# Four-bank walks, swapped counting operands, and node phases run as pipelines of groups, in a graph network on one core

**Profile.** The page is one execution under the profiler, slowest core; times in us unless marked ns, Lnnn a source line. Parts: engine busy times, 40 slices in busy tenths (PEclk is TensorE's granted clock), DMA queues, the critical chain, the costliest instruction groups (busy, mean ns, idle before and its releaser), DMA issues. The chain is left out here.

```text
span 7430.4 us, 132511 instructions
## 1 busy us (share of the span) xinstructions
PE 5609.3 (75%) x18739; PEld 3277.1 (44%) x18740; DVE 4506.5 (61%) x11156; ACT 1488.6 (20%) x4734; POOL 4289.0 (58%) x4503
## 2 busy tenths in 40 slices
PE   6426666665548999999999459999977888888643
PEld 4325445554334555555555323333344444444433
DVE  5577666664347777777777355555555655555455
ACT  0000000001115666666666200000011000000111
POOL 0276666664556777777777567777744665666000
PEclk9768888788778999999899779999988998999876
DMA  0232222224665666666666766666634665556111
GB/s 35 62 97 81 78 78 84 84 82 131 196 192 173 192 193 190 193 191 194 192 193 193 232 185 184 183 184 183 188 115 117 181 174 159 168 165 172 32 59 64
DMA packets 703516, 1086.27 MB, mean 146 GB/s; under 512 B 105773, under 2 KB 538221, under 8 KB 703166
## 3 DMA queue, kind: packets, MB, share of 16 engines
q0 software_dynamic: 224144, 644.50, 29.5%
q1 hardware_dynamic: 479150, 439.58, 21.0%
HBM read 924.58 MB, written 159.74 MB: 146 GB/s over the span
## 5 line engine op out<-in xcount | busy, mean ns | idle before, releaser
L687 PE MATMUL p_acc<-p_rows,p_s 128*128 x5376 | 2278.8, 564 | 329.7 <-DVE sums L677 236.9
L687 PEld LDWEIGHTS p_acc<-p_rows,p_s 128*128 128x128 f32 x5376 | 1028.8, 204 | 1341.1 <-issue 1271.8
L677 DVE TENSOR_TENSOR sums<-sums,p_acc 128x512 f32 (+1 forms) x1344 | 801.7, 597 | 661.5 <-PE p_acc L687 538.0
L851 POOL DMA_INDIRECT p_rows<-tab_y,p_idx x782 | 824.0, 1054 | 436.5 <-issue 246.0
L1516 POOL DMA_INDIRECT p_rows<-tab_h,p_rows x782 | 761.2, 973 | 490.9 <-DMA p_rows<-tab_sorted 289.0
L1180 POOL DMA_INDIRECT sums<-tab_kv,p_idx x832 | 836.0, 1005 | 334.4 <-issue 209.7
L2126 POOL DMA_INDIRECT p_rows<-tab_h,p_idx x782 | 780.6, 998 | 332.8 <-issue 255.2
L1315 PE MATMUL p_d<-p_wd,p_ea 65*128 65x512 f32 x1664 | 959.1, 659 | 0.0
L1214 DVE TENSOR_TENSOR p_qk<-p_sq,sums 128x256 f32<-128x256 f32 x832 | 352.6, 424 | 361.5 <-DMA sums<-tab_kv,p_idx 187.0
L594 POOL DMA_INDIRECT tab_sorted<-sums,p_pidx x416 | 439.3, 1056 | 204.0 <-issue 195.3
L594 POOL DMA_INDIRECT tab_sorted<-sums,n_pidx x371 | 387.0, 1043 | 283.6 <-DMA sums<-in_e_rows 153.8
(11 more groups left out here) (465 smaller groups left out, 7326.1 us busy)
## 6 DMA issues: line engine op xcount, KB each, us to landing
sums<-in_e_rows SPq DMA_DIRECT2D x787, 129.0 KB
p_rows<-tab_sorted SPq DMA_DIRECT2D x391, 258.0 KB
p_rows<-in_e_rows SPq DMA_DIRECT2D x391, 256.0 KB
p_ea<-in_ea_t SPq DMA_DIRECT2D x832, 32.5 KB
sums<-tab_kv,p_idx POOLq DMA_INDIRECT x832
tab_kv<-sums SPq DMA_DIRECT2D x7, 1792.0 KB, 8.9
n_x<-tab_x SPq DMA_DIRECT2D x14, 896.0 KB, 6.4
p_rows<-tab_y,p_idx POOLq DMA_INDIRECT x782
```

What stands on the lines that cost most here:

```text
L677: self.nc.vector.tensor_tensor(sums, sums, self.acc_ps[s % self.banks][:, 0:self.width], ALU.add).then_inc(self.added, 1)
L687: last = self.nc.tensor.matmul(self.acc_ps[s % self.banks][:, 0:self.width], self.s_mat[:, s % self.slots, j, :], flat[:, bass.ds(slot * ( ...
L851: pool.indirect_dma_start(out=walk.rows[:, u, j, 0:D], out_offset=None, in_=k.tab_y, in_offset=bass.IndirectOffsetOnAxis(ap=idx[:, half, 2 ...
```

**Old kernel.**

| | before |
|---|---|
| time, median of 3 runs | 7430.97 us (7423.32 to 7431.12) |
| profiled execution, and its span | 7432.09 us, 7430.4 us |
| busy: PE / DVE / POOL / ACT | 75% / 61% / 58% / 20% |
| counts of destinations (53 to 255 us of the span) | 202 us |
| pass 0 (440 to 1748) | 1308 us |
| node phase 1 (1748 to 2212) | 464 us |
| node phase 2 (4108 to 4326) | 218 us |
| pass 2 with its lists (4326 to 5497) | 1171 us |
| node phase 3 (5497 to 5662) | 165 us |
| pass 3 (5662 to 6912), and rest of the rotations | 1250 us, 93 us |
| node phase 4 (7005 to 7430) | 425 us |
| from one group to the next in phase 4 (7183.18 to 7241.16) | 57.98 us |
| from one tile's product to the next in phase 4 (7217.57 to 7219.73) | 2.16 us |

**Computes.**

```python
edge_index = jnp.stack([src, dst]); edge_index_t = jnp.stack([src, dst], axis=1)
h = relu(_layernorm(x)); x = x + L0(h, W, edge_index)
h = relu(_layernorm(x)); x = x + L1(h, edge_index, edge_weight, edge_attr_64, ...)
h = relu(_layernorm(x)); x = x + L2(h, edge_attr_256, edge_index_t, ...)
h = relu(_layernorm(x)); x = x + L3(h, edge_weight, src, dst)
# L0: h = x @ W; out = segment_sum(h[src] * dinv[src] * dinv[dst], dst)
# L1: q,k,v = projections of layernorm(x); dk,dv = silu(edge_attr @ Wd.T + b)
#     attn = silu(sum(q[dst]*k[src]*dk)) * cutoff(edge_weight)
#     out = x + segment_sum(v[src]*dv*attn, dst) @ Wo.T + bo
# L2: msg_fwd  = [h[src], E] @ W_fwd.T + b_fwd,   summed by dst
#     msg_back = [h[dst], E] @ W_back.T + b_back, summed by src; divided by counts
#     out = layernorm(leaky_relu(agg) + h) * ln_w + ln_b
# L3: m = product of one plane rotation per edge (i=src, j=dst, angle=edge_weight); out = x @ m
```

**Change tried.** Walks: four banks instead of two, and the add of step s comes before the one-hot of step s + 4; ScalarE clears the sums; two steps share one word of the list. Counts: the two operands of the counting product change places. Rotations: `y` and `u` use a bank that was there already, one place later. Node phases 1 to 4: ScalarE's copy of the sums is gone, TensorE reads them in place; rows are loaded a group early; loads and stores of phases 1 and 2 go to ScalarE's queue; the adds of group g - 1 stand between the operations of group g; phase 4 multiplies by the inverse count after the leaky ReLU, and adds the forward part by an identity product. The bias `bo` moves from phase 1 to a product of phase 2.

```diff
-        self.nc.tensor.matmul(self.sum_ps[0:NODE_TILES, :], self.oh_high[:, b, :, t], self.oh_low[:, b, :, t],
+        self.nc.tensor.matmul(self.sum_ps[:, 0:NODE_TILES], self.oh_low[:, b, :, t], self.oh_high[:, b, :, t],
                                         start=False, stop=True, skip_group_check=True)
...
+    def zero(self, act, acc):
+        self.nc.scalar.copy(self.zero1[:, :], self.k.upper[:, 0:1]).then_inc(self.zero1_ready, 1)
+        act.wait_ge(self.zero1_ready, 1)
+        piece = acc.shape[1] // ZERO_PIECES
+        for n in range(ZERO_PIECES):
+            self.nc.scalar.copy(acc[:, n * piece:(n + 1) * piece], self.zero1[:, :].to_broadcast([P, piece])).then_inc(self.added, 1)
     def add(self, dve, acc, base, s, tile):
         dve.wait_ge(self.summed, base + (s + 2))
-        dve.wait_ge(self.added, base + (s + self.banks))
+        dve.wait_ge(self.added, base + (s + ZERO_PIECES))
     def sum(self, pe, base, s, pair):
-        pe.wait_ge(self.arrived, pair + 1)
+        if self.numbers_held:
+            pe.wait_ge(self.arrived, pair + 1)
         pe.wait_ge(self.s_ready, base + (s + 1))
-        pe.wait_ge(self.added, base + (s + 1))
...
                     _, tile = at(i * U, u)
-                    one_hot(i, u + PAIR_LEAD)
                     walk.add(dve, k.acc2, i * U, u, tile)
+                    one_hots(i, u + walk.banks)
...
-            if s not in held:
-                held[s] = eng.value_load(self.list[0:1, bass.ds(base + s, 1)], min_val=0,
-                                         max_val=((PAIRS - 1) << NODE_BITS) + NODE_TILES)
-            w = held[s]
-            pair, tile = w >> NODE_BITS, w & ((1 << NODE_BITS) - 1)
+            if s // 2 not in held:
+                held[s // 2] = eng.value_load(self.words[0:1, bass.ds((base + s // 2 * 2) // 2, 1)], min_val=0,
+                                              max_val=(((PAIRS - 1) << NODE_BITS) + NODE_TILES) * ((1 << 16) + 1))
+            w = held[s // 2] >> (16 * (s % 2))
+            pair, tile = (w >> NODE_BITS) & 511, w & ((1 << NODE_BITS) - 1)
...
-        self.y_ps, self.u_ps = ps(name + "y_ps", [P, D]), ps(name + "u_ps", [P, 2, D])
+        self.u_ps = self.v_ps[1]
+        self.y_ps = self.u_ps[:, 0, :]
...
 # node phase 1, SyncE
                 def _(g):
-                    sp.wait_ge(stored, g * 32)
-                    sp.dma_start(xg[:, :, :], tiles(k.x)[:, bass.ds(g * GROUP, GROUP), :]).then_inc(loaded, 16)
                     for n in range(per_group):
                         edges.load(nc, sp, k, g * per_group + n, n % EARLY_RING, g * EARLY_TURNS + n // EARLY_RING)
-                    sp.wait_ge(pb.used, g * GROUP + GROUP)
-                    sp.dma_start(tiles(k.tab_x)[:, bass.ds(g * GROUP, GROUP), :], xg[:, :, :]).then_inc(stored, 16)
-                    sp.dma_start(tiles(k.tab_kv)[:, bass.ds(g * GROUP, GROUP), :], kv[:, :, :]).then_inc(stored, 16)
...
 # node phase 4, ScalarE
+                act_project(nc, act, 0, pa, 4, turned_ps, turned_sb)
+                for g in range(GROUPS + 1):
+                    if g > 0:
+                        act_project(nc, act, g - 1, pb, 2, turned_ps, turned_sb)
+                    if g < GROUPS:
+                        act_root(nc, act, g, 0, 2, nb)
+                        act_root(nc, act, g, 1, 2, nb)
+                    if g + 1 < GROUPS:
+                        act.wait_ge(pb.product, g * GROUP)
+                        act_project(nc, act, g + 1, pa, 4, turned_ps, turned_sb)
...
 # node phase 4, SyncE
+                for g in range(GROUPS + 1):
+                    if g + 1 < GROUPS:
+                        sp.wait_ge(pa.turned, (g + 1) * GROUP)
+                        load(xs[g + 1], k.tab_x2, g + 1, x_in)
+                        sp.wait_ge(h_used, g)
+                        load(hs[(g + 1) % 2][:, :, :], k.tab_h, g + 1, h_in)
+                    if g + 2 < GROUPS:
+                        sp.wait_ge(pa.product, (g + 1) * GROUP)
+                        load(fs[g % 2][:, :, :], k.tab_f, g + 2, f_in)
+                    if g > 0:
+                        sp.wait_ge(pb.used, g * GROUP)
+                        sp.dma_start(tiles(k.out)[:, (g - 1) * GROUP:g * GROUP, :], xs[g - 1]).then_inc(stored, 16)
...
 # node phase 4, TensorE
+                back(0)
+                for g in range(GROUPS + 1):
+                    if g > 0:
+                        pe.wait_ge(pa.copied, min(g + 1, GROUPS) * GROUP)
+                        pe_project(nc, pe, k, g - 1, pb, zs[g - 1], 2, turned_ps, turned_sb, [(out_ps, k.rot_t)])
+                    if g + 1 < GROUPS:
                         pe.wait_ge(pb.copied, g * GROUP)
                         back(g + 1)
```

More of the change, by code:

```diff
@@ L262, in _ @@
                 counts.pe_tiles(pe, COUNT_GROUPS - 1, 0, 0, COUNT_TILES)
-                counts.pe_end(pe)
+                counts.pe_totals(pe)
 def walk_lists(nc, k, name, by_source=False):
@@ L508, in multiply @@
                 last = nc.tensor.matmul(out[:, u % out.shape[1], 0:width], turned_sb[:, u % 2, q * P:(q + 1) * P], w[:, q, :],
-                                        start=(q == 0), stop=(q == parts - 1))
+                                        start=(q == 0), stop=(q == parts - 1 and extra is None))
+        if extra is not None:
+            last = extra(u)
         last.then_inc(s.product, 1)
@@ L530, in act_project, with dve_norm @@
             last.then_inc(s.copied, 1)
-def dve_norm(nc, dve, link, g, n, per_group, sb, x, out):
+        if after is not None:
+            after(u)
+def dve_norm(nc, dve, link, g, n, per_group, sb, x, out, beside=None, out_free=None):
+    beside = beside or (lambda part: None)
     for u in range(GROUP):
@@ L568, in norm_buffers, with bank_done, group @@
     return b
+def bank_done(u):
+    return min(u // 2 * 2 + 2, GROUP)
+def group(ap, g, width=D, part=0):
+    size = GROUP * width
+    return ap[:, g * size + part * GROUP * D:g * size + part * GROUP * D + GROUP * D].rearrange("p (n d) -> p n d", d=D)
 def tiles(ap):
@@ L686, in sum @@
         for j in range(2):
-            last = self.nc.tensor.matmul(self.acc_ps[s % self.banks][:, 0:self.width], self.s_mat[:, s % self.slots, j, :],
+            last = self.nc.tensor.matmul(self.acc_ps[s % self.banks][:, 0:self.width], self.s_mat[:, s % self.banks, j, :],
                                          flat[:, bass.ds(slot * (2 * self.row) + j * self.row, self.width)],
@@ L828, in pass_0 @@
         idx = sb("p0_idx", [P, 2, 2 * PAIR_RING], I32)
-        walk = PairWalk(nc, k, sb, ps, sem, "p0_", D, D, banks=2)
+        walk = PairWalk(nc, k, sb, ps, sem, "p0_", D, D, numbers_held=True)
         rot = Rotation(nc, k, sb, ps, sem, "rm0_", k.spare)
@@ L868, in _, with one_hots @@
                 at, fresh = walk.entries(dve)
-                def one_hot(i, s):
+                def one_hots(i, s):
                     pair, _ = at(i * U, s)
[L872 to L878, removed]
+                    walk.one_hots(dve, i * U, s, pair, k.ids[:, 0, bass.ds(pair * 2, 2)].unsqueeze(2))
+                for s in range(walk.banks):
+                    one_hots(0, s)
                 def rank_part(i, u):
@@ L933, in _ @@
                 rot.dve_end(dve, BESIDE)
-                dve.wait_ge(walk.added, PAIR_STEPS + walk.banks)
+                dve.wait_ge(walk.added, PAIR_STEPS + ZERO_PIECES)
             @block.scalar
             def _(act):
+                walk.zero(act, k.acc)
                 rot.act_begin(act)
@@ L1025, in _, with load, roots @@
             def _(act):
[L1026 to L1035, removed]
+                def load(g):
+                    nc.scalar.dma_start(xs[g], tiles(k.x)[:, g * GROUP:(g + 1) * GROUP, :]).then_inc(loaded[g % 2], 16)
+                load(0)
+                act.sem_inc(pa.src_ready, GROUPS)
+                act.wait_ge(w0_in, 16)
+                act_project(nc, act, 0, pa, 2, turned_ps, turned_sb)
+                act.wait_ge(weights, 64)
+                for g in range(GROUPS + 1):
+                    if g + 1 < GROUPS:
+                        act.wait_ge(pa.turned, (g + 1) * GROUP)
+                        load(g + 1)
+                    def roots(u):
+                        if g < GROUPS and u in (3, 6):
+                            act_root(nc, act, g, u // 3 - 1, 2, nb)
+                    if g == 0:
+                        roots(3)
+                        roots(6)
+                    else:
+                        act.wait_ge(pb.src_ready, g)
+                        nc.scalar.dma_start(tiles(k.tab_x)[:, (g - 1) * GROUP:g * GROUP, :], xs[g - 1]).then_inc(x_stored, 16)
+                        act_project(nc, act, g - 1, pb, 2, turned_ps, zt_sb, lng, lnb, after=roots)
+                    if g + 1 < GROUPS:
+                        act_project(nc, act, g + 1, pa, 2, turned_ps, turned_sb)
+                    if g > 0:
+                        act.wait_ge(pb.used, g * GROUP)
```

(107 more changed lines are left out.)

311 lines of the change are left out of this document (156 added, 155 removed).

**Forecast.** Stages stand between barriers, so each gain counts fully, bounded by whatever then ends last in its stage. The stage gains sum to 445 us, giving 6985 us; range 6820 to 7150 us, chance 0.96 faster.

**After the run.** Change in run time: -6.9%.

The new kernel takes 6917.73 us (median of 4 runs, 6904.25 to 6927.03) against 7431.05 us: the ratio is 0.9308, with a 95% interval of 0.9286 to 0.9330.

The account below looks back on a forecast made before the run.

Parts of the forecast that it names:

- phase 4: Node phase 4: early loads remove VectorE's 15.00 us wait; ScalarE's roots leave about 45 us a group instead of 58; 85 less.
- phase 1: Node phase 1, 464 us: with transfers taken off SyncE, scatters about 1.4 us each, transfers filling over 0.8; 370 us, 95 less.
- first counting: First counting stage: swapped counting operands may shorten products if weight loads cost less per column than moving columns; 30 us less.
- pass 0: Pass 0, where VectorE is behind: four banks and half the list reads should give 40 us.
- pass 2: Pass 2: bound by TensorE, busy 1085 of 1171 us; swapping counting operands may shorten its 784 products; 60 us less.
- pass 3: Pass 3: TensorE and VectorE stop taking turns; four banks and half the list reads should give 90 us.
- danger: Passes 0 and 3: new orders add 0.5 us to each of 896 steps, 448 us; about 7730 us; slower 0.03.
- Phases 2 and 3: Node phases 2 and 3: together 45 us less.
- the next floor: Pass 2: after TensorE, GpSimd's 780.6 + 255.2 us is the next limit.

**Why the prediction was right, and where its steps were wrong.**

The forecast of 6985 us was 67 us above the 6917.73 us measured, inside its range. Every stage that it named got shorter, but it had the cause wrong in two of the passes, and a size wrong in several stages. The main cause of the 513 us is one that it did not count as a gain: the products of layer 3's rotations stand one place later in TensorE's order, worth 181 us. The rest lies mostly in the first counting (94 us), phase 4 (77) and phase 1 (65).

That the total came so near is partly luck: first counting and pass 0 gave 131 us more than forecast, phases 1 to 4 and pass 2 together 74 less, and pass 3 gave 94 for a forecast of 90 by another cause.

**Passes with rotations: right that they gain, wrong why.** The forecast put 90 us in pass 3 down to four banks and half the list reads. The stage lost 94 us, but not for that. With TensorE held to two banks again the kernel took 6930.6 us, 13 more, which is no more than scatter. With two banks, and the rotations' products y (made from the rotation matrix) and u (made from y, and added to that matrix) back at their old places, it took 7111.4 us. Passes 0 and 3 were then as long as before the change (1271 and 1220 us from first to last gather, against 1272 and 1218). This is the main cause, the largest single part of the gain: 181 us, measured with two banks, of the 201 us that the two passes gave. At its old place y stood right behind other rotation products, whose results VectorE takes before it updates the rotation matrix, and y needs that update. TensorE stood there 44.4 us in pass 3 and 64.9 in pass 0, the walk's sums behind it came late, and VectorE waited 87.7 and 77.5 us more for them. One place later the update is done, and this wait of TensorE's is gone in both passes. The forecast had named this move only as a danger.

Of the walk's own edits nothing is left in pass 3. Singly, two banks made it 5 us longer, and a list read in each step with the clearing on VectorE 25; the new order in a step had cost about as much. With the walk wholly as of old and only the rotations' places new it took 1137 us, against 1132 in the new kernel.

**Pass 0: mis-sized, 40 us against 107.** It needs two edits at once. With a list read in each step, and clearing, back on VectorE, pass 0 took 1255 us in place of 1168; with the rotations' old places on two banks 1271; with the old walk and the new places 1285. Either limit alone keeps the pass long, so their single effects must not be added. How much the list reads are worth stays open: those put back cost VectorE more (253.9 us idle before its 0/1 matrices) than the simpler ones of the old kernel (221.2; 135.5 in the new one).

**First counting: the condition was right, the size wrong, 30 us against 93.5.** The forecast asked that weight loads cost less per column than moving columns. The swap of the counting product's operands makes 49 columns move in place of 128. Products fell from 183.2 to 82.4 us, and loading weights did not get slower with more columns (169 ns for 49, 149 ns for 128). With the operands put back this stage grew by 94 us, to 202 (one run). The Trainium skill's page "TensorE: Matmul & The Clock Gate", section "Weight-path perf modes — Fast Weight Load (FWL) and DoubleRow", says that a faster load is used for full sets of 128 weights that are not fp32, strided ones too; the durations here agree with it, and no run shows the mode itself.

**Pass 2: a wrong bound, 60 us against 36.** The step took TensorE, busy 1085 of 1171 us, for the limit. With the counting operands back its busy time rose from 929 to 1070 us and the pass, at 1081 us from first to last gather against 1087, did not grow. So busy matmul time is not the bound here. GpSimd's gathers fill the pass: 780.2 us busy and 275.0 of issue, with only 22.0 us left of their waits for a free place in the ring, 77.6 before. The forecast had them as the next floor, at 1036 us. With the per-step reads and the clearing back on VectorE the pass took 17 us more. Its first product came 30.3 us after the first gather there, as before the change, and 6.6 in the new kernel, so an earlier start is enough to explain these 17. How the other 19 come about stays open.

**Phase 1: mis-sized, 95 us against 65.** The forecast had GpSimd's scatters of edge rows follow each other every 1.4 us once SyncE's queue carried edge rows alone. GpSimd's waits for edge rows did get shorter, from 107.0 to 52.4 us in this phase, but the 34 waits left come about once a turn of the ring of seven. Transfers ran at 230 GB/s in place of 189, and were busy 0.75 of the time, not the over 0.8 that the forecast asked for. What sets that was not tried, and no run put the queues back alone. Phases 2 and 3 gave 33 us of 45, of which 25 in phase 3 (162 to 137 us); in phase 2, where transfers ran at 242 GB/s before and 248 after, 8. Why was not tried either.

**Phase 4: right, with its mechanism, 85 us against 77.** VectorE's 15 us wait for rows in each group is gone, and ScalarE's second root was to hold a group at about 45 us; the trace has 45.8. The two parts of that 45 differ a little: the root came 25.3 us after the group began (28 forecast), and a tile took 2.60 us (2.2), with one more product in it. With the root moved behind the next group's copies a group took 34.1 us and the phase 276 us in place of 345 (one run, in which the counting operands were put back as well, in other stages).

**Not slower, but one danger was real.** The new order in a step of the walk, the sum before the 0/1 matrices of four steps later, does cost time: with the matrices of three steps later first, as of old, the kernel takes 6877.0 us, 41 less. The forecast feared 448 us from this and from the rotations' new places; the latter were the gain.

Pass 1, whose code is the same, was 17.6 us shorter; over all eight kernels of this case it lay between 1852 and 1869 us, 1868 in one whose neighbouring stages were as in the new kernel, so this is scatter.

**What to carry to other kernels.**

Where two in-order engines feed each other, place a product that needs the other engine's answer one piece of independent work later: here that was worth 181 us, while two more buffers were worth 13, no more than scatter. An engine's long busy share does not make it the bound; add work to it and see whether the stage grows. And when two limits lie close together, undo edits in groups as well as one by one, since each alone can look worth all of the gain, or none.

**What was not expected of the hardware.**

A register read with its unpacking costs VectorE time that no busy column shows: about 224 more reads in pass 0, one for each step in place of one for two, added 118 us of idle time that the profile calls "issue". In passes 2 and 3 they added 65 and 84 us, and the passes grew by only 17 and 25, late starts included.

While VectorE cleared 12800 numbers in each partition in 10.72 us at the start of pass 0, GpSimd's first gather, begun 0.84 us earlier, took 12.82 us instead of the usual 0.95; with ScalarE clearing it took 1.48 us. Beside the 21.39 us clearing of pass 2 gathers kept their 0.95 us. The Trainium skill's page "SBUF — State Buffer", section "Who interferes with whom", says that a VectorE instruction with at most one input in SBUF, outside certain fast modes, does not hold GpSimd up: pass 2 agrees with that, pass 0 does not, and what differs between them was not tried.
